# Two ternary feed-forward stages, a linear-attention stage and a 4-bit feed-forward stage reordered

### Which function is being tuned?

```python
# ternary feed-forward (L0 and L1; L0 adds EPS to the scale, L1 clips it)
def _quant_weight(w):
    scale = jnp.mean(jnp.abs(w)) + EPS
    return jnp.clip(jnp.round(w / scale), -1.0, 1.0), scale
def _quant_act(x):
    s = jnp.max(jnp.abs(x), axis=-1, keepdims=True) / 127.0 + EPS
    return jnp.clip(jnp.round(x / s), -128.0, 127.0), s
h = jax.nn.silu(_bitlinear(x, w1)) * _bitlinear(x, w2)
return _bitlinear(h, w3)

# linear attention (L1)
q = query @ Wq.T
gate = jax.nn.sigmoid(query @ Wg.T + bg)
k, v = jnp.split(kv @ Wkv.T, 2, axis=-1)       # q, k then go through _feature_map, by heads
kv_summary = jnp.einsum('bhsd,bhse->bhde', k, v)
z = 1.0 / (jnp.einsum('bhld,bhd->bhl', q, k.sum(axis=-2))[..., None] + EPS)
attn = jnp.einsum('bhld,bhde->bhle', q, kv_summary) * z
out = attn * gate @ Wo.T

# 4-bit feed-forward (L2): two codes in a byte, one scale for 32 weights
NVFP4_LUT = [0.0, 0.5, 1.0, 1.5, 2.0, 3.0, 4.0, 6.0, 0.0, -0.5, -1.0, -1.5, -2.0, -3.0, -4.0, -6.0]
inter = gelu(x @ Wg.T) * (x @ Wu.T)
out = inter @ Wd.T
```

### What was edited?

In both ternary stages two of the three weight sums, the scaling of two matrices and the small product `ys` go from VectorE to ScalarE. The first matrix is finished before the second is begun, activations 4 to 7 are rounded after the weights, ScalarE scales half of the activations later, and TensorE issues the gate product of tile t+2 ahead of the down product of tile t-1. In linear attention the last summary of a chunk is put behind the next chunk's first query product, and ScalarE and VectorE take the inverse and the division of the chunk before ahead of the gates. The 4-bit stage decodes by moving each code's bits into the exponent and mantissa of a float and multiplying by 2^126 and the scale, on VectorE alone, one matrix at a time, and TensorE waits for each matrix of a block by itself. The lists of semaphores and tiles, which only follow this, are left out below (`CODE_BITS = -0x7E400000`, `CODE_UNIT = 2.0 ** 126`).

```diff
@@ ternary stages, VectorE @@
...
                 def rounded(t):
-                    dve.tensor_scalar(ys[:, t:t + 1], wsc[:, 2:3], sh[:, t:t + 1], None, ALU.mult)
                     dve.wait_ge(hs_ready, t + 1)
                     if t >= 2:
                         dve.wait_ge(ph_ready, t - 1)
@@ -996,32 +995,31 @@
 
                 def add(t):
                     dve.wait_ge(y_ready, t + 1)
+                    dve.wait_ge(ys_ready, t + 1)
                     x = tile_of(g.X, t)
                     dve.scalar_tensor_tensor(x, py[:, :], ys[:, t:t + 1], x, ALU.mult, ALU.add).then_inc(y_added, 1)
 
+                dve.wait_ge(w_loaded[0], 16)
+                dve.tensor_reduce(asum[:, 0:1], wf[0][:, :], AX.X, ALU.add, apply_absolute_value=True).then_inc(asum_ready, 1)
                 for t in range(4):
-                    quantised(t)
-                for k in range(3):
-                    dve.wait_ge(w_loaded[k], 16)
-                    last = dve.tensor_reduce(asum[:, k:k + 1], wf[k][:, :], AX.X, ALU.add, apply_absolute_value=True)
-                last.then_inc(asum_ready, 1)
-                for t in range(4, 8):
                     quantised(t)
                 dve.wait_ge(total_ready, 1)
                 scale_of(dve, wsc[:, :], winv[:, :], pw[:, 0:3], 1.0 / (hidden * D)).then_inc(winv_ready, 1)
                 dve.drain()
+                dve.tensor_scalar(wf[0][:, :], wf[0][:, :], winv[:, 0:1], 1.0, ALU.mult, ALU.min)
                 for k in range(2):
-                    dve.tensor_scalar(wf[k][:, :], wf[k][:, :], winv[:, k:k + 1], 1.0, ALU.mult, ALU.min)
                     dve.tensor_scalar(gs[:, k, :], sx[:, :], wsc[:, k:k + 1], None, ALU.mult)
                 dve.drain()
-                for k in range(2):
-                    dve.tensor_scalar(wf[k][:, :], wf[k][:, :], -1.0, MAGIC, ALU.max, ALU.add)
+                dve.tensor_scalar(wf[0][:, :], wf[0][:, :], -1.0, MAGIC, ALU.max, ALU.add)
+                dve.drain()
+                dve.tensor_scalar(wq[0][:, :], wf[0][:, :], MAGIC, None, ALU.subtract).then_inc(wq_ready, 1)
+                for k in range(1, 3):
+                    dve.wait_ge(w_scaled, k)
+                    dve.tensor_scalar(wf[k][:, :], wf[k][:, :], 1.0, -1.0, ALU.min, ALU.max)
                     dve.drain()
-                    dve.tensor_scalar(wq[k][:, :], wf[k][:, :], MAGIC, None, ALU.subtract).then_inc(wq_ready, 1)
-                dve.wait_ge(wd_scaled, 1)
-                dve.tensor_scalar(wf[2][:, :], wf[2][:, :], 1.0, -1.0, ALU.min, ALU.max)
-                dve.drain()
-                dve.tensor_scalar(wq[2][:, :], wf[2][:, :], MAGIC, MAGIC, ALU.add, ALU.subtract).then_inc(wq_ready, 1)
+                    dve.tensor_scalar(wq[k][:, :], wf[k][:, :], MAGIC, MAGIC, ALU.add, ALU.subtract).then_inc(wq_ready, 1)
+                for t in range(4, 8):
+                    quantised(t)
                 for t in range(NT):
                     product(t)
                     if t >= 1:
@@ -1037,6 +1035,10 @@
 
             @block.scalar
             def _(act):
+                for k in range(1, 3):
+                    act.wait_ge(w_loaded[k], 16)
+                    act.activation(wq[k][:, :], wf[k][:, :], ACT.Abs, accum_out=asum[:, k:k + 1])
+                    act.drain().then_inc(asum_ready, 1)
                 act.preload_act_table_set("silu_and_others")
 
                 def scaled_x(t):
@@ -1058,6 +1060,7 @@
                 def scaled_h(t):
                     act.wait_ge(ih_ready, t + 1)
                     act.activation(h[t % 2][:, :], h[t % 2][:, :], ACT.Copy, scale=ih[:, t:t + 1]).then_inc(hs_ready, 1)
+                    act.activation(ys[:, t:t + 1], sh[:, t:t + 1], ACT.Copy, scale=wsc[:, 2:3]).then_inc(ys_ready, 1)
 
                 def turned_h(t):
                     act.wait_ge(ph_ready, t + 1)
@@ -1066,13 +1069,18 @@
                     act.activation(hqT[t % 2][:, :], ph[:, :], ACT.Copy).then_inc(hqT_ready, 1)
 
                 act.wait_ge(ix_ready, 1)
-                for t in range(NT):
+                for t in range(8):
                     scaled_x(t)
                 turned_x(0)
+                turned_x(1)
                 act.wait_ge(winv_ready, 1)
-                act.activation(wf[2][:, :], wf[2][:, :], ACT.Copy, scale=winv[:, 2:3]).then_inc(wd_scaled, 1)
-                turned_x(1)
+                for k in range(1, 3):
+                    act.activation(wf[k][:, :], wf[k][:, :], ACT.Copy, scale=winv[:, k:k + 1]).then_inc(w_scaled, 1)
+                for t in range(8, 12):
+                    scaled_x(t)
                 silu(0)
+                for t in range(12, NT):
+                    scaled_x(t)
                 for t in range(NT):
                     if t >= 1:
                         scaled_h(t - 1)
@@ -1138,21 +1146,23 @@
                                        stop=c == HC - 1)
                     mm.then_inc(y_ready, 1)
 
+                pe.wait_ge(asum_ready, 3)
+                pe.matmul(pw[:, 0:3], g.ones[:, :], asum[:, :], start=True, stop=True).then_inc(total_ready, 1)
                 turn_x(0)
                 turn_x(1)
-                pe.wait_ge(asum_ready, 1)
-                pe.matmul(pw[:, 0:3], g.ones[:, :], asum[:, :], start=True, stop=True).then_inc(total_ready, 1)
                 gate(0)
                 up(0)
+                gate(1)
                 for t in range(NT):
-                    if t + 1 < NT:
-                        gate(t + 1)
                     if t + 2 < NT:
                         turn_x(t + 2)
                     if t + 1 < NT:
                         up(t + 1)
                     if t >= 1:
                         turn_h(t - 1)
+                    if t + 2 < NT:
+                        gate(t + 2)
+                    if t >= 1:
                         down(t - 1)
                 turn_h(NT - 1)
                 down(NT - 1)
@@ -1277,6 +1287,9 @@
                     new, old = n < NCH, n >= 1
                     if new:
                         job(n, "Q", 0)
+                    if old:
+                        summary(n - 1, TPC - 1)
+                    if new:
                         job(n, "Q", 1)
                     if old:
                         attend(n - 1, 0)
@@ -1299,7 +1312,6 @@
                     if new:
                         job(n, "K", 3)
                         summary(n, 2)
-                        summary(n, 3)
 
             @block.scalar
             def _(act):
@@ -1339,15 +1351,15 @@
                     if new:
                         job(n, "Q", 0)
                         job(n, "Q", 1)
-                        job(n, "G", 0)
                     if old:
                         inverse(n - 1, 0)
                     if new:
+                        job(n, "G", 0)
                         job(n, "G", 1)
-                        job(n, "K", 0)
                     if old:
                         inverse(n - 1, 1)
                     if new:
+                        job(n, "K", 0)
                         job(n, "K", 1)
                         job(n, "K", 2)
                         job(n, "K", 3)
@@ -1397,17 +1409,15 @@
                         features(n, "Q", 1)
                     if old:
                         denominator(n - 1, 0)
+                        divide(n - 1, 0)
+                        denominator(n - 1, 1)
                     if new:
                         gates(n)
                     if old:
-                        divide(n - 1, 0)
-                        denominator(n - 1, 1)
+                        divide(n - 1, 1)
                     if new:
                         features(n, "K", 0)
                         features(n, "K", 1)
-                    if old:
-                        divide(n - 1, 1)
-                    if new:
                         mask(n, 0)
                     if old:
                         add(n - 1, 0)
@@ -1807,8 +1817,9 @@
 def l2_ffn(nc, g, a):
 
     H, BW, NW, NIT = 2048, 256, 3, 3
+    CODE_BITS = -0x7E400000
+    CODE_UNIT = 2.0 ** 126
     NBLK = H // BW
-    W1 = 2 * NW * BW
     with ExitStack() as ctx:
         s = Scope(nc, g, ctx, "nv")
         w = s.sb("w", [P, NBLK, 2, NW, BW])
@@ -1828,20 +1839,14 @@
 
...
         with nc.Block() as block:
 
             @block.sync
             def _(sp):
                 for b in range(2, NBLK):
-                    sp.wait_ge(scaled, b - 1)
+                    sp.wait_ge(w_ready, NW * (b - 1))
                     codes_in(sp, b)
 
             @block.tensor
@@ -1864,6 +1868,8 @@
 
                 def gate_up(k, b, t0, n):
                     for c, dst, ready in ((0, pg, g_ready), (1, pu, u_ready)):
+                        if t0 == 0 and n == 0:
+                            pe.wait_ge(w_ready, NW * b + c + 1)
                         for kc in range(DC):
                             mm = pe.matmul(dst[:, k % 2, :], w[:, b, kc, c, n:BW:2], g.XT[:, kc, t0:t0 + CH], start=kc == 0, stop=kc == DC - 1)
```

(81 more changed lines are left out.)

### What does the profiler show before the change?

One profiled execution on the slowest core, in us unless ns is written; L12 is line 12 of the kernel. 1 busy time (PEld: TensorE's weight loads), 2 busy tenths in 40 slices (PEclk: granted clock), 3 DMA queues, 4 the chain that ended last, 5 costly groups with the idle time before them and its releaser, 6 DMA issues. The chain is left out here.

```text
span 4647.8 us, 143172 instructions
## 1 busy us (share of the span) xinstructions
PE 3963.7 (85%) x62052; PEld 2603.5 (56%) x62052; DVE 3130.9 (67%) x5769; ACT 2221.8 (48%) x4151; POOL 1510.8 (33%) x1605
## 2 busy tenths in 40 slices
PE   7627886677767887999899999999999998689999
PEld 6515654323324775444576777777777776355555
DVE  7898935788887887754677777777777776521111
ACT  3446633554444554322566666666666665221111
POOL 1001200198894220000444344444444443112222
PEclk9859987888889998999899999999999999789999
DMA  1000000133332000000100000010010000041111
GB/s 35 19 27 11 2 13 21 61 121 112 125 133 69 2 2 28 28 0 10 43 26 22 22 25 22 22 26 22 22 29 22 22 13 4 7 136 54 53 50 44
DMA packets 72969, 175.13 MB, mean 38 GB/s; under 512 B 14578, under 2 KB 27892, under 8 KB 69748
## 3 DMA queue, kind: packets, MB, share of 16 engines
q1 hardware_dynamic: 72340, 165.96, 11.6%
HBM read 163.04 MB, written 2.88 MB: 36 GB/s over the span
## 5 line engine op out<-in xcount | busy, mean ns | idle before, releaser
L1731 POOL TENSOR_TENSOR ssm_ub<-ssm_dtu,ssm_bcn 128x512 f32<-128x512 f32 x256 | 324.6, 1295 | 299.5 <-DMA ssm_bcn<-ssm_bct 297.1
L3095 DVE TENSOR_TENSOR moe_hh<-moe_si,moe_pu 128x512 f32<-128x512 f32 x104 | 71.5, 688 | 450.5 <-PE moe_pu L2984 444.2
L2536 POOL TENSOR_TENSOR dn_gm<-dn_cb,dn_cs 128x256 f32<-128x256 f32 x128 | 76.8, 621 | 670.5 <-DMA dn_cb<-dn_cum 437.0
L3028 ACT ACTIVATE moe_si<-moe_pg 128x512 f32<-128x512 f32 x104 | 62.1, 597 | 467.2 <-PE moe_pg L2984 467.2
L1630 ACT ACTIVATE ssm_da<-core_XN,ssm_al 128x504 f32<-128x504 f32 x240 | 163.1, 683 | 252.1 <-DVE ssm_ph L1798 166.4
L2552 POOL TENSOR_TENSOR dn_eb<-dn_ee,dn_cc 128x512 f32<-128x512 f32 x64 | 66.7, 1042 | 651.8 <-DVE dn_cc L2662 651.8
L3047 POOL TENSOR_TENSOR moe_hw<-moe_hh,moe_cb 128x512 f32<-128x512 f32 x100 | 126.6, 1266 | 444.4 <-DVE moe_hh L3095 392.9
L1618 PE MATMUL ssm_py<-ssm_hc,core_ident 128*128 128x512 f32 x352 | 202.5, 679 | 65.5 <-DVE ssm_hc L1802 35.1
L2303 PE MATMUL dn_po<-dn_wo,dn_cT 128*128 128x256 f32 x1024 | 244.6, 393 | 2.4 <-ACT dn_cT L2470 2.2
L2218 PE MATMUL dn_pm<-dn_zz,dn_XB 32*32 32x32 f32 x16384 | 209.7, 194 | 29.3 <-issue 29.3
L2218 PEld LDWEIGHTS dn_pm<-dn_XB,dn_mb 32*32 32x32 f32 x16384 | 166.4, 105 | 111.8 <-issue 108.6
(11 more groups left out here) (504 smaller groups left out, 10512.6 us busy)
## 6 DMA issues: line engine op xcount, KB each, us to landing
ssm_bcn<-ssm_bct SPq DMA_DIRECT2D x128, 512.0 KB, 3.7
dn_cb<-dn_cum SPq DMA_DIRECT2D x32, 512.0 KB, 4.9
dn_w<-in_dn_w SPq DMA_DIRECT2D x32, 388.0 KB, 3.5
moe_cb<-moe_rows SPq DMA_DIRECT2D x64, 192.0 KB, 2.9
moe_w<-in_moe_w SPq DMA_DIRECT2D x26, 384.0 KB, 7.3
moe_cb<-moe_rows SPq DMA_DIRECT2D x64, 128.0 KB, 3.0
dn_wo<-in_dn_w SPq DMA_DIRECT2D x16, 256.0 KB, 5.9
moe_cb<-moe_rows SPq DMA_DIRECT2D x64, 64.0 KB, 2.6
```

The source lines that it names most:

```text
L1731: pool.tensor_tensor(ub[u % NUB][:, :], dtu[q % 2][:, c, :], bcn[i % NB][:, 0, :], ALU.mult).then_inc(ub_ready, 1)
```

### How long did it take before?

| | before |
|---|---|
| median of 3 runs | 4644.61 us (4644.49 to 4649.68) |
| profiled execution | 4649.62 us, span 4647.8 us |
| TensorE busy (matmul) | 3963.7 us, 85% |
| VectorE busy | 3130.9 us, 67% |
| ScalarE busy | 2221.8 us, 48% |
| first ternary stage's loop, 346 to 400 us | TensorE 39.03, VectorE 47.88, ScalarE 40.55 of 54 us; clock 1.00 |
| second ternary stage, 780 to 830 us | TensorE 28.61, VectorE 46.27, ScalarE 33.99 of 50 us; clock 0.81 |
| linear attention, 620 to 755 us | TensorE 114.80, VectorE 47.67, ScalarE 31.16 of 135 us; clock 0.86 |
| 4-bit stage, 1829 to 1991 us | TensorE 149.55, VectorE 127.60, ScalarE 54.75 of 162 us; clock 0.97 |
| 4-bit stage, 2020 to 2165 us | TensorE 145.00, VectorE 72.32, ScalarE 35.05 of 145 us; clock 1.00 |

### What happened to the run time?

The kernel now needs 1.4% less time.

The changed kernel takes 4579.91 us (median of 4, 4575.09 to 4590.03) against 4646.63 us (4644.49 to 4649.68) for the kernel before. The ratio is 0.986 with a 95% interval of 0.9847 to 0.9872, so about 65 us are gone where 43 were forecast, and the time lies 9 us under the lower end of the range. The profiled execution took 4575.09 us, with a span of 4573.3 us.

A forecast was written before the change was run, and what follows sets the result against it. It took TensorE to bound the 4-bit stage and nearly fill linear attention, and a TensorE cycle to bind the ternary loop. 8 + 10 + 18 + 8 = 44 us, 43 kept: 4644.6 - 43 = 4601.6 us, range 4589 to 4617.

The forecast's parts named there:

- the sum: Whole kernel: the gains forecast for its stages total 44 us, of which 43 are kept for waits that only move.
- Linear attention, forecast 8 us: Linear attention: TensorE's waits of 10.1 and 5.7 us for the divided output shrink, except in the last chunk; 8 us.
- 4-bit stage, forecast 18 us: 4-bit stage: of 21.9 us waiting for decoded weights, about 12 are the first block's, whose decoding chain shrinks; 18 us.
- Ternary loops, forecast 8 us: Ternary loops: gate product ahead breaks the cycle through TensorE, VectorE then binds without ys; 0.25 us a tile, 8 us.
- The cycle of down product, gate product and silu: Ternary loop: down product delays gate product, for which ScalarE waits 0.97 us; a tile takes about 4.45 us.
- Ternary setups, forecast 10 us: Ahead of both ternary loops: two of three sums and one scaling go to ScalarE; 10 us for both setups.
- The other side: Whole kernel: ScalarE's sums, VectorE's decoding stalls and TensorE's lower clock cost 60 us, giving 4662 us; chance of slower 0.02.

### Why was the prediction wrong?

The forecast was 43 us less, from 4644.6 to 4601.6 us, with 4589 us as the lower bound. The kernel came to 4579.9 us. The direction was right, and so was, for every stage, the kind of wait that went. The step that failed is the price of a pause of TensorE in linear attention and in the 4-bit stage: the sum took the pause's own length, or part of it, and nothing for the lower clock behind it.

**The main cause of the outcome, and of the miss.** Linear attention and the 4-bit stage gave 58 us of the 76.6 us that the four stages fell by (28.0 and 30.1 us). In both, TensorE is the bound and has pauses, and the granted clock fell after pauses. Taking most of them out removed 14.4 and 21.4 us of idle time, and the same matmuls then took 13.6 and 8.7 us less: 22.3 us that no term of the sum had. For linear attention this was shown by experiment: with the old order and all its waits kept, and junk matmuls, whose result nobody uses, put into the pauses, the clock stayed at 1.00 in the three stretches where it had been 0.68 to 0.81, and the stage fell from 175.0 to 163.0 us. For the 4-bit stage the fall of the clock was read from the traces and no run isolates it. The 8.7 us there hold for this pair of traces: in four of six traces of the old form the clock fell behind the first pause of 12.2 us only, and against those the matmuls took 4.7 us less. In the other two it fell again behind later pauses of 2.7 and 2.1 us; of their 4 us more, 1.3 lie in the layer norm's transposes ahead of the stage's first product. An attempt to fill the first pause did not reach up to the first products and settles nothing.

**Linear attention, forecast 8 us, measured 28.0.** This is the step that failed most. Besides the 13.6 us of clock, the forecast took 8 of the 15.8 us of waits for the divided output, when 10.0 went, and no price at all for moving the last summary, which took 4.4 us off the wait for the mask. The two parts help each other: the summary's place alone took the stage only from 175.0 to 173.8 us, since the clock went on falling behind the waits for the divided output; the division's order alone took it to 153.5 us, and both together to 147.0.

**4-bit stage, forecast 18 us, measured 30.1.** The forecast's account of the waits was right: of 21.9 us that TensorE waited for decoded weights, 2.9 are left, 19.0 gone. The rest is other idle time (2.4 us) and the clock (8.7 us). Most of it comes from the shorter decoding: with TensorE waiting for a whole block of weights again the stage took 356.1 us, 5.4 more than in the changed kernel, of which 3.0 are waiting. The other 2.4 are busy time, which in the changed kernel itself was 339.4 us in one trace and 341.6 in another, so they are not shown to be the wait's.

**Ternary loops, forecast 8 us, measured 7.6.** The cycle of down product, gate product and silu was read rightly: with the gate product put back behind the down product the loops took 6.2 and 1.5 us more, all of their gain. But the forecast gave both stages 0.25 us a tile, 4 us each, from a reading of the first alone; the first gave 6.2 us and the second 1.4, so that the sum fits is in part luck. Moving the small product ys to ScalarE was credited with a part; alone it has none, and its share behind the new order was not tested.

**Ternary setups, forecast 10 us, measured 11.** Right. Two sums and one scaling left VectorE (the third matrix was scaled on ScalarE already). The second stage gained only 4.2 us to the first one's 6.8. Its matrices are smaller, so that two sums are 3.4 us there and not 4.4; its weights came in later, so that ScalarE waited 2.1 us for them; and the load of ScalarE's function table, now behind the sums, ended 1.5 us after VectorE had the scales for the first activations (0.3 us in the first stage):

```profile
739.33 1.48 ACT L1040 ACTIVATE f_wq<-f_wf 128x1536 bf16<-128x1536 f32 x1 [2.13 <-DMA f_wf<-in_l1f_wu]
...
742.40 0.26 DVE L962 RECIPROCAL f_ix<-f_sx 128x16 f32<-128x16 f32 x1
...
742.85 1.28 ACT L1042 ACT_TABLE_LOAD   x1
744.14 3.30 ACT L1045 ACTIVATE core_XT<-core_XN,f_ix 128x256 f32<-128x256 f32 x8
```

**The other side.** The case for a slower kernel had TensorE's clock falling where it no longer pauses. It is the other way round: it fell after pauses and rose where they went. Nor did the decoding's small operations stall the tiles on VectorE: TensorE's waits for VectorE's tiles in the 4-bit stage fell from 2.7 to 0.3 us.

**The whole time.** The four stages fell by 76.6 us in the traces and the medians by 66.7 us. Stages that were not touched vary by more than that difference from one execution to the next, so it has no cause that these runs could show.

### What carries over to other kernels?

Where TensorE bounds a stage, price a removed pause twice: its own length, and the time that the matmuls after it spend at the lower clock, read from the clock of the stretches behind the pause (here stretches at 0.68 to 0.81 once a chunk made a 28 us gain out of 14 us of waits). Find the pauses behind which the clock falls, and remove those first: here the waits for the divided output, up to 2.4 us in the first three chunks. With them gone and 5.9 us of short waits kept, the stage fell by 21.5 us; with the short waits gone and them kept, by 1.2. Where a wait cannot be removed, harmless matmuls in it can hold the clock (7 us in the last chunk). And judge such changes stage by stage, over several traces: here a changed stage repeated within some 2 us while the whole kernel moved by 10 us and more.

### What did the runs show of the hardware?

- TensorE's clock fell behind pauses, and while TensorE was at work again. In linear attention before, it went from 1.00 to 0.50 within 2 us of the end of a pause of 2.41 us; in the last chunk of the changed kernel it went to 0.50 at 704 us, behind pauses of 1.48 and 1.38 us with 1.1 us of work between them. It stayed at 1.00 over single pauses of 1.48 us, one in each chunk, with the division's order changed alone, and in the old 4-bit stage with TensorE idle for 1.74 of every 20 us from 1910 to 1990 us. The pause of 2.87 us ahead of the 4-bit stage's first product left it at 1.00 in the first trace of the changed kernel and not in the second (0.83 over 20 us), so the length of one pause does not settle it. The Trainium skill, "TensorE: Matmul & The Clock Gate", section "Part 1: The HAM clock gate", tells of two levels, 1.2 and 2.4 GHz, and of a clock that falls when TensorE stands idle and rises when it works. The traces and the run with the filled pauses agree.
- Matmuls whose result nobody uses held the clock too: they made a stage with more work shorter, 163.0 against 175.0 us.
- Each of ScalarE's two weight sums (2048 columns, absolute value with a running sum) took 1.91 us and a read of the accumulator 0.18 us, against 2.23 us for the same sum on VectorE, and it stood ahead of the stage's table load without a load of its own. The Trainium skill, "ScalarE: Activation LUTs", section "Table sets: the hidden batching unit", says that cheap functions such as this one are in every table set; the trace agrees.
- A one-column multiplication took 0.28 us on ScalarE and 0.20 us on VectorE.
